# A scan behind an attention layer: one front sample moved into the attention's last sample, scan operands at every fourth partition, second half one round sooner

### Which function is being tuned?

```python
# layer 0
q, k, v_flat = projections of the layer-normed x (demodulated weights), v_flat also times s2
attn = softmax(q k^T * scale)
out = (attn v) @ w_weight.T * w_dc
x = x + out + (v_flat @ u_weight.T) * u_dc
# layer 1
xr, gate = split(x @ W_in.T)
xr = xr + t_emb
xc = silu(causal depthwise conv of 4 taps over tokens (xr) + b_conv)
xn = layernorm(xc) * ln_g + ln_b
Bm, Cm, dt = split(xn @ W_xproj.T, 3)
dt = tanh(dt @ W_dt.T + b_dt) * 0.01
Ad = 1.0 + dt * -tanh(A_log)
Bd = Bm * minimum(norm(xn), 1.0)
def step(h, inputs):                      # 256 steps, all samples at once
    ad, bd, xt, ct = inputs
    h = clip(h * ad[:, :, None] + bd[:, :, None] * xt[:, None, :], -10.0, 10.0)
    return h, einsum('bd,bdh->bh', ct, h)
y = ys + D * xn
x = x + y * silu(gate) @ W_out.T
```

### What was edited?

project_in(0), the ScalarE work on it and convolve(0) move into the attention's last sample; for b = 0 it uses PSUM banks 2 and 3. The last sample's own output projections go to banks 6 and 7, behind to_tokens(0). The splits of d and b work in place in PSUM, without the buffer rem, and the square root of the norms is taken for seven samples ahead of the eighth. The rows of bst and xst lie at every fourth partition, the matmul of a step reads all 128 partitions in place of 88, and all of xst1 is filled with ones. The first load of the scan is cut at step 8. Tokens 128 to 255 are prepared in five rounds in place of six, and their b, d and x are stored one round sooner. Several buffers change their place in SBUF.

```diff
@@ -37,8 +37,8 @@
 
 PAIRS = [(0, 0), (1, 0), (2, 0), (0, 1), (1, 1), (0, 2)]
 XRING = 5
-KU = 88
-X_ROWS = ((0, 3), (64, 2), (80, 1))
+FIRST = 8
+X_ROWS = ((0, 3), (33, 2), (97, 1))
 B_GROUPS = ((0, 0), (27, 3))
 RS = 16
 R = S // RS
@@ -57,9 +57,9 @@
 FINISHED = [(b, 0) for b in range(B)] + [(b, 1) for b in range(B)]
 IN_FRONT = B + B // 2
 GATES_IN = {5: (0,), 6: (1,), 7: (2, 3)}
-LATER = {0: (8,), 1: (9, 10), 2: (11, 12), 3: (13,), 4: (14,), 5: (15,)}
-FINISH_LATER = {0: (12,), 2: (13,), 3: (14,), 4: (15,)}
-SECOND_B = 5
+LATER = {0: (8, 9), 1: (10, 11), 2: (12, 13), 3: (14,), 4: (15,)}
+FINISH_LATER = {0: (12,), 1: (13,), 2: (14,), 3: (15,)}
+SECOND_B = 4
...
@@ -139,17 +139,17 @@
         def sb0(name, shape, dt=F32):
             return l0.enter_context(nc.sbuf_tensor(name, shape, dt))
 
-        w5 = sb0("w5", [P, 5, HT, H])
         xt = sb0("xt", [P, NT, H])
         s1b = sb0("s1b", [P, B, H])
         wsq = sb0("wsq", [P, 5, HT, H])
+        qst = sb0("qst", [P, 2, NH, S], BF16)
+        kst = sb0("kst", [P, 2, NH, S], BF16)
+        w5 = sb0("w5", [P, 5, HT, H])
         xnb = sb0("xnb", [P, HALVES, H])
         xnT = sb0("xnT", [P, HT, S])
         qk = sb0("qk", [P, 2, HT * S])
         part = sb0("part", [P, 2, 3, HT * S], BF16)
 
-        qst = sb0("qst", [P, 2, NH, S], BF16)
-        kst = sb0("kst", [P, 2, NH, S], BF16)
         vT = sb0("vT", [P, HT, B * S])
         vp = sb0("vp", [P, 2, HALVES, NH // 2, 4, HD])
         mx = sb0("mx", [P, HALVES, NH])
@@ -160,13 +160,6 @@
         attT = sb0("attT", [P, HT, S])
         l0.close()
 
-        zlast = sb("zlast", [P, C])
-        z56 = sb("z56", [P, 2, C])
-        zst = [win[:, j // 2, (j % 2) * C:(j % 2 + 1) * C] for j in range(4)]
-        zst += [lnb_rep[:, :, :].rearrange("p c q -> p (c q)"), z56[:, 0, :], z56[:, 1, :], zlast[:, :]]
-        cst = sb("cst", [P, 2, CW])
-        mask4 = sb("mask4", [P, 4, 40])
-        xst0 = sb("xst0", [P, RS, C], BF16)
         conv_bufs = ExitStack()
 
         def sbc(name, shape, dt=F32):
@@ -177,10 +170,19 @@
         conv_bufs.close()
         xst1 = sb("xst1", [P, RS, C], BF16)
         past_conv = sb("past_conv", [P, 2 * CT * (TAPS - 1)])
+        xcT = sb("xcT", [P, CT, S])
+        bst = sb("bst", [P, 2, RS, P], BF16)
+        cst = sb("cst", [P, 2, CW])
+        past_weights = sb("past_weights", [P, 320])
+        xc = sb("xc", [P, NT, C])
+        mask4 = sb("mask4", [P, 4, 40])
+        zlast = sb("zlast", [P, C])
+        z56 = sb("z56", [P, 2, C])
+        zst = [win[:, j // 2, (j % 2) * C:(j % 2 + 1) * C] for j in range(4)]
+        zst += [lnb_rep[:, :, :].rearrange("p c q -> p (c q)"), z56[:, 0, :], z56[:, 1, :], zlast[:, :]]
+        xst0 = sb("xst0", [P, RS, C], BF16)
         xst = (xst0, xst1)
-        bst = sb("bst", [P, 2, RS, P], BF16)
         gateT = sb("gateT", [P, CT, B * S])
-        xc = sb("xc", [P, NT, C])
         bpart = sb("bpart", [P, 3, HALVES, P], BF16)
         dpart = sb("dpart", [P, 3, HALVES, P], BF16)
         xpart = sb("xpart", [P, XRING, 3, C], BF16)
@@ -206,9 +208,7 @@
         ipc = sb1("ipc", [P, S])
         rr = sb1("rr", [P, S + 1])
         dr = sb1("dr", [P, S])
-        rem = sb1("rem", [P, P])
         zeros = sb1("zeros", [P, 1734], BF16)
-        xcT = sb1("xcT", [P, CT, S])
...
@@ -319,19 +319,19 @@
                 for k in range(XRING):
                     sp.wait_ge(s[f"xs_out{k}"], 16 * len(range(k, tiles, XRING)))
 
-            def load_x(i):
+            def load_x(i, name, lo=0, hi=RS):
 
                 for at, run in X_ROWS:
-                    sp.dma_start(xst[i % 2][at:at + run * B, :, :],
-                                 xs_d[0:run, :, i * RS:(i + 1) * RS, :].rearrange("k b t c -> (k b) t c"))\
-                      .then_inc(s[f"ld_x{i % 2}"], 16)
-
-            def load_b(i):
-
-                for at, row, count in ((0, 0, 27), (64, 27, 24)):
+                    sp.dma_start(xst[i % 2][at:min(at + 4 * run * B, P):4, lo:hi, :],
+                                 xs_d[0:run, :, i * RS + lo:i * RS + hi, :].rearrange("k b t c -> (k b) t c"))\
+                      .then_inc(s[name], 16)
+
+            def load_b(i, name, lo=0, hi=RS):
+
+                for at, row, count in ((0, 0, 27), (33, 27, 24)):
                     rows = bd_d[row * BP:(row + count) * BP].rearrange("(r t c) -> r t c", r=count, c=P)
-                    sp.dma_start(bst[at:at + count, i % 2, :, :], rows[:, i * RS:(i + 1) * RS, :])\
-                      .then_inc(s[f"ld_b{i % 2}"], 16)
+                    sp.dma_start(bst[at:min(at + 4 * count, P):4, i % 2, lo:hi, :],
+                                 rows[:, i * RS + lo:i * RS + hi, :]).then_inc(s[name], 16)
 
             def store_d(t):
 
@@ -354,7 +354,7 @@
 
             sp.wait_ge(s["const_pool"], 3)
             sp.wait_ge(s["xcT_ready"], B)
-            sp.dma_start(xst1[24:64, :, :], xst0[24:64, :, :]).then_inc(s["ones_in"], 16)
+            sp.dma_start(xst1[:, :, :], xst0[:, :, :]).then_inc(s["ones_in"], 16)
             for j in range(B - 2):
                 store_xn(j)
                 store_parts(j)
@@ -368,11 +368,14 @@
             store_b(sp, 0, range(3))
             store_parts(B - 1)
             parts_stored(B)
-            load_x(0)
+            load_x(0, "ld_xf", 0, FIRST)
             sp.wait_ge(s["bd_out0"], 16 * 7)
-            load_b(0)
-            load_x(1)
-            load_b(1)
+            load_b(0, "ld_bf", 0, FIRST)
+            load_x(0, "ld_x0", FIRST)
+            load_b(0, "ld_b0", FIRST)
+            sp.wait_ge(s["ones_in"], 16)
+            load_x(1, "ld_x1")
+            load_b(1, "ld_b1")
             for j in range(B, IN_FRONT):
                 store_xn(j)
             load_xn(0)
@@ -396,8 +399,8 @@
                         sp.wait_ge(s["bd_out1"], 16 * 7)
                         parts_stored(NT)
                     sp.wait_ge(s["u_done"], (i + 1) * RS)
-                    load_x(i + 2)
-                    load_b(i + 2)
+                    load_x(i + 2, f"ld_x{i % 2}")
+                    load_b(i + 2, f"ld_b{i % 2}")
             store_out(R - 2)
             store_out(R - 1)
             sp.wait_ge(s["o_out"], R * 16)
@@ -425,8 +428,9 @@
                     nc.gpsimd.tensor_tensor(part[:, w, 2 - 2 * w, :], qk[:, w, :], part[:, w, 1, :], ALU.subtract)\
                         .then_inc(s["part_ready"], 1)
 
+            pool.wait_ge(s["xnb_ready"], B)
+            nc.gpsimd.memset(xrp[:, :, :, 0:TAPS - 1], 0.0).then_inc(s["const_pool"], 1)
             pool.wait_ge(s["x1_ready"], B)
-            nc.gpsimd.memset(xrp[:, :, :, 0:TAPS - 1], 0.0).then_inc(s["const_pool"], 1)
             own.mark(nc.gpsimd.memset(mask4[:, :, :], 0.0))
             nc.gpsimd.memset(xst0[:, :, :], 1.0)
             nc.gpsimd.memset(cst[:, :, :], 0.0)
@@ -603,9 +607,35 @@
                     ins = nc.scalar.activation(vp[:, par, t, :, 0:4:3, :], src, ACT.Copy)
                 ins.then_inc(s["v_in"], 1)
 
+            def take_projection(b):
+
+                act.wait_ge(s["xr_done"], b * 2 + 2)
+                if b >= 2:
+                    act.wait_ge(s["conv_done"], b - 1)
+                for c in range(CT):
+                    ins = nc.scalar.activation(xrp[:, b % 2, c, TAPS - 1:],
+                                               bank[(4 if b else 2) + c // 2][:, (c % 2) * S:(c % 2 + 1) * S],
+                                               ACT.Identity, bias=cond[:, c, b:b + 1])
+                ins.then_inc(s["xr_in"], 1)
+
+            def last_tap(b):
+
+                act.wait_ge(s["xr_in"], b + 1)
+                if b >= 2:
+                    act.wait_ge(s["xcT_ready"], b - 1)
+                for c in range(CT):
+                    ins = nc.scalar.activation(acc[:, b % 2, c, :], xrp[:, b % 2, c, TAPS - 1:], ACT.Identity,
+                                               bias=bcv[:, c:c + 1], scale=wcv[:, c, TAPS - 1:TAPS])
+                ins.then_inc(s["tap3_ready"], 1)
+
             def sample(b, par, last):
 
-                if not last:
+                if last:
+                    act.wait_ge(s["ld_l1"], 16 * 11)
+                    act.wait_ge(s["const_pool"], 2)
+                    take_projection(0)
+                    last_tap(0)
+                else:
                     take_xn(b + 1, False)
                     take_qk(b + 1, False)
                     take_vt(b + 1)
@@ -642,31 +672,7 @@
                     sample(i * 2 + (k + 1), (k + 1) % 2, False)
             sample(B - 1, 1, True)
 
-            act.wait_ge(s["ld_l1"], 16 * 11)
-            act.wait_ge(s["const_pool"], 2)
-            act.wait_ge(s["x1_ready"], B)
             nc.scalar.activation(tA[:, :], tA[:, :], ACT.Tanh).then_inc(s["dt_out"], 1)
-
-            def take_projection(b):
-
-                act.wait_ge(s["xr_done"], b * 2 + 2)
-                if b >= 2:
-                    act.wait_ge(s["conv_done"], b - 1)
-                for c in range(CT):
```

(156 more changed lines are left out.)

### What does the profiler show before the change?

One profiled execution on the slowest core, in us unless ns is written; L12 is line 12 of the kernel. 1 busy time (PEld: TensorE's weight loads), 2 busy tenths in 40 slices (PEclk: granted clock), 3 DMA queues, 4 the chain that ended last, 5 costly groups with the idle time before them and its releaser, 6 DMA issues.

```text
span 629.3 us, 8878 instructions
## 1 busy us (share of the span) xinstructions
PE 494.3 (79%) x3256; PEld 289.6 (46%) x3256; DVE 472.4 (75%) x785; ACT 242.7 (39%) x495; POOL 190.3 (30%) x213
## 2 busy tenths in 40 slices
PE   2775888888888888687899970088999959999996
PEld 2653564646555564246799860012333313333333
DVE  2835577676858685864799797089999958999994
ACT  2341535455454545052888775204332101111111
POOL 5310020202021120004400076307777623334332
PEclk9965799999999999897999997579999989999999
DMA  9767025254452618000500236867777565556510
GB/s 358 262 114 137 15 43 110 55 99 82 70 107 46 128 26 149 3 3 1 196 32 1 60 126 180 143 152 149 183 170 170 102 114 113 102 105 131 106 43 26
DMA packets 41821, 66.19 MB, mean 105 GB/s; under 512 B 18250, under 2 KB 32970, under 8 KB 38794
## 3 DMA queue, kind: packets, MB, share of 16 engines
q1 hardware_dynamic: 37874, 61.91, 44.0%
q0 software_dynamic: 528, 3.55, 1.5%
q10 hardware_dynamic: 3376, 0.16, 0.3%
HBM read 41.88 MB, written 23.02 MB: 103 GB/s over the span
## 4 chain that ended last, share of the span: by engine, by line
PE 41%; DVE 28%; DMA 18%; ACT 5%; issue 3%; SPq 2%; POOL 2%; DVEq 0%; ACTq 0%; POOLq 0%
DMA kst<-qk_d 8%; DVE win L1501 7%; PE bank L848 7%; PE bank L1171 5%; PE bank L1131 4%; PE bank L1008 4%; PE bank L1142 4%; DMA qst<-mT 4%; DVE mx L1306 4%; DVE z L1501 4%; PE bank L867 4%; PE bank L904 2%; PE bank L877 2%; PE bank L1080 2%; DVE lnb_rep L1501 2%
## 5 line engine op out<-in xcount | busy, mean ns | idle before, releaser
L1131 PE MATMUL bank<-xst,bst 88*128 88x512 bf16 x256 | 83.2, 398 | 52.5 <-DMA bst<-bd_d 30.2
L1306 DVE TENSOR_REDUCE mx<-bank 128x2 f32<-128x512 f32 x128 | 79.6, 684 | 22.6 <-PE bank L867 21.7
L621 ACT ACTIVATE ex<-bank 128x512 f32<-128x512 f32 x128 | 65.6, 642 | 31.5 <-PE bank L877 31.5
L421 POOL TENSOR_TENSOR qk<-qk,part 128x512 f32<-128x512 f32 x16 | 20.0, 1253 | 188.8 <-ACT part L583 188.8
L1501 DVE CUSTOM_DVE_ANT_0 win<-win,bank,hi 128x512 f32<-128x512 f32 x96 | 71.8, 748 | 3.4
L1131 PEld LDWEIGHTS bank<-xst,bst 88*128 88x128 bf16 x256 | 25.0, 99 | 106.1 <-issue 40.9
L1324 DVE TENSOR_TENSOR esum<-ex 128x1024 f32<-128x1024 f32 x32 | 39.1, 1222 | 34.2 <-ACT ex L621 33.8
L848 PE MATMUL bank<-xnT,w 128*128 128x256 f32 x192 | 50.3, 412 | 4.8 <-ACT xnT L568 4.8
L877 PE MATMUL bank<-qst,kst 97*128 97x256 bf16 x256 | 40.1, 284 | 17.3 <-DMA qst<-mT 14.7
L867 PE MATMUL bank<-kst,qst 96*128 96x256 bf16 x256 | 39.0, 282 | 13.5 <-DMA kst<-qk_d 8.8
L771 ACT ACTIVATE ytk<-bank,ybias 128x512 f32<-128x512 f32 x15 | 10.3, 687 | 98.8 <-PE bank L1142 98.8
(11 more groups left out here) (194 smaller groups left out, 983.0 us busy)
## 6 DMA issues: line engine op xcount, KB each, us to landing
qk_d<-part SPq DMA_DIRECT2D x64, 96.0 KB, 2.5
xs_d<-xpart SPq DMA_DIRECT2D x16, 384.0 KB, 7.7
xst<-xs_d SPq DMA_DIRECT2D x16, 384.0 KB
xn_d<-xc SPq DMA_DIRECT2D x16, 256.0 KB, 4.9
xst<-xs_d SPq DMA_DIRECT2D x16, 256.0 KB
xtk<-xn_d SPq DMA_DIRECT2D x64, 64.0 KB
bd_d<-zeros POOLq DMA_DIRECT2D x1, 3468.0 KB, 12.2
qst<-qk_d SPq DMA_DIRECT2D x8, 384.0 KB, 4.5
```

What stands on the lines that cost most here:

```text
L621: nc.scalar.activation(ex[:, g, n % 4, :], bank[4 + n % 4][:, :], ACT.Exp, scale=SCALE)\
L1131: mm(bank[t % 4][:, :], bst[0:KU, slot, t % RS, :], xst[slot][0:KU, t % RS, :], start=True, stop=True)\
L1306: v.tensor_reduce(mx[:, :, HEADS[n]:HEADS[n] + 1], bank[4 + n % 4][:, :].rearrange("p (t k) -> p t k", t=HALVES), AX.X, ALU.max)\
```

### How fast was the old version?

| what | value |
|---|---|
| median of 3 runs | 633.78 us (631.16 to 634.06) |
| the profiled execution, its own time | 631.09 us |
| span of the trace | 629.3 us |
| TensorE busy | 494.3 us, 79% |
| VectorE busy | 472.4 us, 75% |
| ScalarE busy | 242.7 us, 39% |
| GpSimd busy | 190.3 us, 30% |

### What did the forecast say?

The prediction took TensorE's in-order work to set the time at the border of the layers. Border 8.5, square root and copies 2.5, first loads 4 and scan 6 summed to 21 us off 633.78, so 612.8; predicted 612.5 us, range 605 to 621.

### Did it help?

New time over old: 0.960, so faster.

The changed kernel took 608.8 us (606.16 to 609.93, 4 runs) where the kernel before took 632.47 us on the same chip (630.95 to 634.06, 4 runs): ratio 0.960, 95% interval 0.956 to 0.964. On another chip it took 609.17 us against 632.1 us: ratio 0.963, 0.957 to 0.969. The span of the trace fell from 629.3 to 606.4 us, by 22.9 us.

What follows compares the result with a forecast made beforehand.

Steps and rivals of the forecast that it cites:

- the way in which the kernel could get slower: Scan: rows at every fourth partition make tile loads land later than 12.5 us; 28 us more wait, time near 641.
- The step on the scan: Scan: TensorE's 7.0 us wait before step 128 goes by storing one round sooner; fewer rounds may give back 1; 6 us.
- The step on the first loads: In front of the scan: first loads took 10.01 us to land; half the x bytes go ahead, so 4 us off.
- The step on the square root and the splits: In front of the scan: the 1.28 us table load leaves the chain, with the copies into rem; about 2.5 us go.
- The step on the border of the layers: Layer border: to_tokens(0) about 20 us sooner, 11 us left after work and a wait behind it; net 8 to 9 us.
- the cost inside the last attention sample: Last attention sample: convolve(0), 4.84 us of VectorE, exceeds its idle time behind add_l0; an estimated 3 us taken off the gain.

### Why was the prediction right in its time and wrong about where the time comes from?

- The forecast of 612.5 us, with a range of 605 to 621, held: the time is 608.8 us, 23.7 us less than the kernel before beside it, where 21 us were forecast.
- **The main cause, which the prediction missed**: half of the gain comes from laying the rows of the scan's operands at every fourth partition. The kernel before with this alone took 620.71 us against 632.1 us, 11.4 us of the 22.9 us that the whole change gains on that chip. By the traces it gains 7.4 us in the scan and 4.2 in front of it. The prediction gave the spacing nothing, and named it as the way in which the kernel could get slower, to 641 us. The opposite happened: the changed kernel with packed rows took 624.52 us, 13 to 15 us more, with loads of which two took 13.24 and 15.81 us to land where a tile of the scan lasts 12.5 us.
- The step on the scan said that the one wait of 7.0 us ahead of step 128 goes because the second half's b and d are stored a round sooner, less 1 us for fuller rounds. The step failed in its cause and was too small: the scan got 9.1 us shorter. With the spacing alone, and b and d stored as late as before, the wait fell to 1.6 us; with everything but the earlier store it was 2.2 us; with packed rows and the earlier store it only moved to step 112 and took 6.3 us, and the scan took 224.6 us, 4.4 more than before. So the wait was one for slow loads (the load that ended it took 8.75 us to land, and 4.77 with the spacing alone), and the earlier store is worth some 2 us on top of quick loads, while with slow ones it did not shorten the scan. In the kernel before TensorE came out of the 7.0 us of waiting at half its clock (0.52 of full speed granted in the 5 us behind it), and VectorE waited another 1.3 us there; fuller rounds cost nothing that VectorE waited for.
- The step on the first loads said 4 us, from the cut at step 8. The first b landed in 2.21 us in place of 10.01, 7.8 us less. The cut does act as forecast, and more: in the changed kernel with packed rows the landing took 4.27 us, 5.7 less. But the spacing alone does nearly the same (3.98 us), and on top of it the cut is worth 2.1 (4.30 us with spaced rows and tile 0 loaded whole). Against the 7.8 us stand some 3.3 us of slower issues of the stores of b and of the loads, which the forecast put at nothing. In front of the scan, 7.1 us were gained in all, where 6.5 were forecast: that the sum came out is in part luck.
- The step on the square root and the splits said 2.5 us, as the square root's table load of 1.28 us leaves the chain and the copies into rem go. From the last to_tokens to the first store of b 36.6 us pass in place of 38.8, 2.2 us less, so the size held, but half of the mechanism did not. The table load of 1.28 us still stands on the chain, now ahead of the eighth sample's square, and VectorE still waits 2.1 us for the norms (3.1 before). What got shorter is ScalarE's work right ahead of the norms (a gate of 0.97 us and a split of 0.52 us stand elsewhere now) and VectorE's split of d, which took 1.6 us in place of 4.1, where its copy into rem was only 0.28 of them; against it the multiply that makes bnt took 1.28 us in place of 0.29. No run parts these, so what made up the 2.2 us stays open.
- The step on the border of the layers said 8 to 9 us, and 6.7 us were measured. The mechanism was right: with the border put back, the kernel took 616.18 us, 5 to 7 us more than the changed one. What TensorE gives behind the last sample was forecast well: from the last matmul that sums exponentials (esum) to the end of the last to_tokens 70.1 us pass before and 58.9 now, 11.2 less, where 11 were forecast (though the 6.48 us, read as two project_in, are one, at a granted clock of 0.56). The term that was mis-sized is the cost inside the last attention sample, put at 3 us: from the first maxima of the scores that VectorE takes for that sample to its last esum matmul 32.4 us pass in place of 27.1, 5.3 us more. The three traces with the old border have 27.1 to 28.1 us there, the five with the new one 32.1 to 35.4. So the border itself gives 5.9 us, and the other 0.9 of the 6.7 arose ahead of the sample, where TensorE's and VectorE's instructions are the same and all eight traces differ by up to 5 us. In the sample, project_in(0) now holds up the scores, and VectorE waits 3.9 us for its maxima there, where its longest wait for them was 1.1; then convolve(0) stands ahead of the first esum and takes 4.83 us of a VectorE that had been waiting for 3.8 us behind add_l0. That project_in(0) stood at a lower granted clock (0.68, 5.41 us) is not the reason: in the run with packed rows it took 3.72 us, and the stretch 32.1 us all the same.

The parts add up in the trace, in this order: border 6.7, spacing 11.5, cut 2.1, earlier store 2, square root and splits 2.2 are 24.5 us, less 1.8 us of slower issues of b's stores, 22.7 of the 22.9 us. The shares hang on the order: taken away last, from the otherwise changed kernel, the spacing costs 13.3 us of the span (619.7 against 606.4), nearly all in the scan, as in front of it the cut stands in for it.

### What carries over to other kernels?

When a wait ends on a DMA, ask first why the transfer is slow, and only then whether it could be issued sooner; here the layout of the 48 rows of x and 51 rows of b over the partitions was worth 11 us, and an earlier issue 2 us. The kernel before had packed rows and so slow loads in every round, yet one long wait, of 7.0 us, in the round where six stores stood ahead of a load in SyncE's queue; so the longest wait does not name its cause. Two edits that shorten the same transfer, here the spacing and the cut, do not add up: each brought 10.01 us to about 4, both to 2.21. Work put into a gap of one engine takes its time from the chain when another engine's order runs through it.

### What did the runs show of the hardware?

In the same 50 us of the scan (530 to 580), the columns being the window, its length, each engine's busy time with its count, the granted clock, the DMA engines' busy share and GB/s; first the kernel before, then the changed one, then the changed one with packed rows, then the kernel before with the spacing alone:

```profile
530.00:580.00 50.00, 46.55 (x256) 17.38 (x256) 47.74 (x65) 7.89 (x16) 19.13 (x29) 1.00 0.56 111
```

```profile
530.00:580.00 50.00, 45.83 (x252) 17.44 (x256) 47.77 (x64) 7.75 (x17) 19.23 (x28) 1.00 0.37 112
```

```profile
530.00:580.00 50.00, 45.59 (x253) 17.32 (x256) 47.77 (x64) 7.89 (x16) 19.23 (x28) 1.00 0.57 111
```

```profile
530.00:580.00 50.00, 45.60 (x252) 17.35 (x255) 47.74 (x65) 7.90 (x16) 19.29 (x28) 1.00 0.37 112
```

The bytes are the same, 111 to 112 GB/s, and the DMA engines are busy 0.56 and 0.57 of the time with packed rows, 0.37 with spaced ones: a third less time for the same bytes. The Trainium skill, page "SBUF — State Buffer", section "Door 1: The DMA port swizzle", says that four neighbouring partitions share one of 16 ports for DMA, and that the bandwidth depends on how many ports a transfer's partitions reach. By that rule the 24 rows at partitions 0 to 23 reach six ports, and at every fourth partition from 0 to 92 all 16; the measured shares agree in direction. No run here parts the ports from the spacing as such, so the mechanism stays argued; that the spacing is what makes the loads quick is shown.

The spacing has a price at the issuing engine. Issues of the loads of x and b (ns: shortest, median, longest), before and after:

```profile
L325 SPq DMA_DIRECT2D xst<-xs_d x48: 295/317/465, 397.5 to 592.4; - x48
L333 SPq DMA_DIRECT2D bst<-bd_d x32: 287/312/679, 398.6 to 593.2; - x32
```

```profile
L325 SPq DMA_DIRECT2D xst<-xs_d x51: 522/613/1239, 389.7 to 570.1; - x51
L333 SPq DMA_DIRECT2D bst<-bd_d x34: 722/728/736, 391.8 to 571.6; - x34
```

The median issue of x takes 613 ns in place of 317, and that of b 728 ns in place of 312; with packed rows in the changed kernel they are 322 and 312 ns. The SyncE queue has room for it in the scan, where SyncE still waited 74.4 us in all for tiles of the output, but in front of the scan it stands on the chain. The stores of b ahead of the scan also took longer to issue (3.5 us for three in place of 1.6). That is not the spacing: the kernel before with the spacing alone did not show it (1.6 us), and the changed kernel with packed rows did (3.4 us); what causes it stays open.
